# Two chunks of every eighth row merged into one TensorE lot

## The edit

For every eighth row (rows 7, 15, 23, 31 of a half) the two chunks are added before TensorE. `a` is replaced by its sign in the matmul weights, and its size goes into the projections of layer 0 (`AT_scaled`, `b0_scaled`); so the chunks may be added with a sign, sigma = sign(a0) sign(a1) per partition. GpSimd makes the second chunk's 8 signed blocks into a buffer `signed`, one block in each of 8 lots, beginning 11 lots ahead; VectorE makes all 8 blocks of the summed lot, each as a maximum of the first chunk and an addition of the signed block. 120 lots of a turn are left, 8 of them summed. The shares are worked out anew, with other estimated costs, and may now leave GpSimd out of a lot. The semaphore increment `pool_begun` in each lot of GpSimd and the small `memset`s on VectorE (`wait_carrier`, `score_carrier`) go. Some setup buffers share memory with later ones.

```diff
+def summed(t):
+    return t % LOTS_B // EC % SUMMED_EVERY == SUMMED_AT      # 8, 7
+def has_lot(t):
+    return not (summed(t) and t % EC)
+def signed_block(t):
+    for k in SUMMED_LOTS:
+        if 0 <= t - (k - SIGNED_FROM) < BLOCKS:               # 11, 8
+            return k, t - (k - SIGNED_FROM)
+    return None
...
-VECTOR_BLOCK, VECTOR_START, SCALAR_BLOCK, POOL_BLOCK, POOL_START = 2.67, 0.69, 3.57, 4.5, 2.2
+VECTOR_BLOCK, VECTOR_START, SCALAR_BLOCK, POOL_BLOCK, POOL_START, VECTOR_SUMMED, POOL_SIGNED = 2.67, 0.69, 3.57, 4.5, 1.0, 3.92, 5.33
...
+        if signed_block(t):
+            q += POOL_SIGNED
+        if not has_lot(t):
+            share = (0, 0, 0)
+        elif summed(t):
+            share = (BLOCKS, 0, 0)
+            v += BLOCKS * VECTOR_SUMMED
+        else:
+            share = min(((d, BLOCKS - d - a, a) for d in range(1, BLOCKS) for a in range(1, BLOCKS + 1 - d)),
+                        key=lambda share: sorted(costs(share), reverse=True))
...
 # GpSimd, blocks(turn, t)
                 if p == 0:
...
+                    gp.tensor_scalar(U_floor[:, y], U_signed[:, y], sigma_limit[:], None, ALU.min)
+                    gp.tensor_scalar(U_ceiling[:, y], U_signed[:, y], sigma_limit[:], None, ALU.max).then_inc(clamps_ready, 1)
+                if signed_block(t):
+                    k, n = signed_block(t)
+                    order = SUMMED_LOTS.index(k)
+                    if n == 0:
+                        gp.wait_ge(clamps_ready, turn.at(2, y + 1))
+                        taken_place, taken_rnd = ring_place(SUMMED_LOTS[order - 1])
+                        need(gp, by_dve[taken_place], turn.at(ROUNDS, taken_rnd + 1 - (0 if order else ROUNDS)))
+                    at = node(k, n) // SUMMED_EVERY
+                    made = gp.tensor_scalar(signed[:, n], W_signed[:, y], U_ceiling[:, y, at:at + 1], U_floor[:, y, at:at + 1], ALU.min, ALU.max)
+                    if n == BLOCKS - 1:
+                        made.then_inc(signed_ready, 1)
+                if not count:
+                    return
                 need(gp, freed[place], turn.at(ROUNDS, rnd))
-                gp.sem_inc(pool_begun, 1)
...
 # VectorE, one_piece()
+                if summed(t):
+                    if first == 0:
+                        dve.wait_ge(signed_ready, lot["turn"].at(len(SUMMED_LOTS), SUMMED_LOTS.index(t) + 1))
+                    i = node(t, first)
+                    piece = dve.scalar_tensor_tensor(ring[:, place, g, half * N:(half + 1) * N], w, U[:, y, c, i:i + 1],
+                                                     signed[:, first], ALU.max, ALU.add)
...
 # VectorE, pre(), stats(), post()
-                    dve.memset(wait_carrier[:], 0.0)
-                    dve.memset(score_carrier[:], 0.0)
...
 # ScalarE, pre(), evacuate
+                    act.activation(U_signed[:, y], side[y][:, N + SUMMED_AT:2 * N:SUMMED_EVERY], ACT.Identity, bias=sigma_b0[:], scale=sigma[:])
+                    act.activation(W_signed[:, y], W_bank[y][:, N:2 * N], ACT.Identity, scale=sigma[:])
...
 # TensorE, lot()
-                pe.wait_ge(by_dve[place], turn.at(ROUNDS, rnd + 1))
-                pe.wait_ge(by_act[place], turn.at(ROUNDS, rnd + 1))
-                pe.wait_ge(by_pool[place], turn.at(ROUNDS, rnd + 1))
+                for engine, done in ((VECTOR, by_dve), (SCALAR, by_act), (POOL, by_pool)):
+                    if SHARES[t][engine]:
+                        before, per_turn = lots_by(engine, t)
+                        pe.wait_ge(done[place], turn.at(per_turn, before + 1))
...
 # TensorE, body()
-                    if turn.has_main:
+                    if turn.has_main and has_lot(t):
                         lot(turn, t)
```

More of the change, by code:

```diff
@@ L49, with ring_place, last_lot @@
 LOTS = 2 * LOTS_B
+RING = 8
 BLOCKS = GROUPS * NB
-RING = 8
-ROUNDS = LOTS // RING
+SUMMED_EVERY = 8
+SUMMED_AT = SUMMED_EVERY - 1
+SIGNED_FROM = 11
+def summed(t):
+    return t % LOTS_B // EC % SUMMED_EVERY == SUMMED_AT
+def has_lot(t):
+    return not (summed(t) and t % EC)
+LOT_NUMBER = [sum(has_lot(n) for n in range(t)) for t in range(LOTS + 1)]
+SUMMED_LOTS = [t for t in range(0, LOTS, EC) if summed(t)]
+ROUNDS = LOT_NUMBER[LOTS] // RING
+SUMMED_NODES = N // SUMMED_EVERY
+def ring_place(t):
+    return LOT_NUMBER[t] % RING, LOT_NUMBER[t] // RING
+def last_lot(y):
+    return max(t for t in range(y * LOTS_B, (y + 1) * LOTS_B) if has_lot(t))
+def signed_block(t):
[3 more added lines that the diff above has]
+    return None
 LEAD = 3
@@ L93, in stage_costs @@
         put(vector, PRE[h], half, stats=5.5)
-        put(scalar, PRE[h], half, norm=7.7, copy=3.6, evacuate=24)
+        put(scalar, PRE[h], half, norm=7.7, copy=3.6, evacuate=30)
         put(pool, PRE[h], half, stats=20)
@@ L116, in share_blocks, with costs, lots_by @@
     for t in range(LOTS):
-        def ends(share):
+        def costs(share):
             d, g, a = share
[L119 to L125, removed]
+            return (v + VECTOR_START * (1 + d % 2) + d * VECTOR_BLOCK, q + (POOL_START + g * POOL_BLOCK if g else 0.0), s + a * SCALAR_BLOCK)
+        if signed_block(t):
[8 more added lines that the diff above has]
+                        key=lambda share: sorted(costs(share), reverse=True))
+            v, q, s = costs(share)
+        shares.append(share)
+        v += vector[t]
+        q += pool[t]
+        s += scalar[t]
     return shares
 SHARES = share_blocks()
+VECTOR, POOL, SCALAR = range(3)
+def lots_by(engine, t):
+    place = ring_place(t)[0]
+    having = [n for n in range(LOTS) if has_lot(n) and ring_place(n)[0] == place and SHARES[n][engine]]
+    return sum(n < t for n in having), len(having)
 def spare_blocks():
@@ L153, in vector_pieces @@
     left, held = SHARES[t][0], []
+    if summed(t):
+        return [(n, n + 1) for n in range(left)], left - SPARE_BLOCKS[t]
     for _ in range(SPARE_BLOCKS[t]):
@@ L186, in gnn_stack, with __init__ @@
     class Turn:
[L189 to L195, removed]
+        def __init__(self, m):
+            self.m = m
+            self.has_main = m < PAIRS
+            self.has_post = [1 <= m <= PAIRS, self.has_main]
+            self.has_l12 = 1 <= m <= PAIRS
+            self.has_l3 = m >= 2
+            self.pre_next = m < PAIRS - 1
         def at(self, per_turn, more):
-            if self.it is None:
-                return per_turn * self.m + more
-            return self.it * per_turn + (2 * per_turn + more)
+            return per_turn * self.m + more
     def need(eng, sem, value):
-        if isinstance(value, int) and value <= 0:
-            return
-        eng.wait_ge(sem, value)
+        if value > 0:
+            eng.wait_ge(sem, value)
     def run_turns(eng, body):
         for m in range(PAIRS + 2):
-            body(Turn(m=m))
+            body(Turn(m))
     with ExitStack() as ctx:
@@ L232, in gnn_stack @@
         b0_col = sb("b0_col", [P, EC])
+        a_abs = sb("a_abs", [P, EC])
+        a_minus = sb("a_minus", [P, EC])
+        a_sign = sb("a_sign", [P, EC])
+        a_sign_raw = sb("a_sign_raw", [P, EC])
+        b0_scaled = sb("b0_scaled", [P, EC])
         minus_b0 = sb("minus_b0", [P, EC])
-        AT_minus = sb("AT_minus", [P, N])
+        sigma = sb("sigma", [P, 1])
+        sigma_b0 = sb("sigma_b0", [P, 1])
+        sigma_limit = sb("sigma_limit", [P, 1])
+        AT_scaled = sb("AT_scaled", [P, NB, N])
         a_wide = sb("a_wide", [P, EC, P])
@@ L262, in gnn_stack @@
         U_minus = sb("U_minus", [P, 2, EC, N])
+        W_signed = sb("W_signed", [P, 2, N])
+        U_signed = sb("U_signed", [P, 2, SUMMED_NODES])
+        U_floor = sb("U_floor", [P, 2, SUMMED_NODES])
+        U_ceiling = sb("U_ceiling", [P, 2, SUMMED_NODES])
+        signed = sb("signed", [P, BLOCKS, N])
         W = sb("W", [P, 2, EC, N])
@@ L313, in gnn_stack @@
         inv2 = sb("inv2", [P, 4])
+        raw3 = logit2[:].rearrange("p y r n -> p (y r n)")[:, 0:6 * P].rearrange("p (n k) -> p n k", n=3)
+        raw2, rawu = (weight2[:, 0, n].rearrange("p (n k) -> p n k", n=2) for n in range(NB))
+        maskT_tmp = weight2[:, 1]
         h3T = sb("h3T", [P, 2 * N])
@@ L373, in layer3_parts @@
         def layer3_parts(turn, s):
-            if turn.it is not None or turn.m <= PAIRS:
+            if turn.m <= PAIRS:
                 return [(slice(0, 2 * N), slice(0, 2 * NB), R0, R1, turn.at(STEPS, s + 1 - 2 * STEPS),
@@ L476, in blocks @@
                 row, c = divmod(p, EC)
-                place, rnd = t % RING, t // RING
+                place, rnd = ring_place(t)
                 d, count, _ = SHARES[t]
@@ L532, in setup_layer0 @@
                 dve.wait_ge(loaded, 16 * LOADS0)
-                dve.tensor_scalar(a_window[:, :, ROWS - 1:ROWS], a_col[:].unsqueeze(2), 1.0 - NEG_SLOPE0, None, ALU.mult)
+                dve.tensor_scalar(a_minus[:], a_col[:], -1.0, None, ALU.mult)
+                constant(dve.tensor_scalar(a_sign_raw[:], a_col[:], 0.0, 2.0, ALU.is_ge, ALU.mult), 3)
```

(44 more changed lines are left out.)

24 lines of the change are left out of this document (8 added, 16 removed).

## What the kernel has to compute

```python
# layer 0, h = relu(layernorm(x)); W = bias = adj (256 x 256), F = 128
s1 = einsum('bkf,ef->bke', h, W[:, :F])
s2 = einsum('bkf,ef->bke', h, W[:, F:])
pre = s1[:, :, None, :] + s2[:, None, :, :] + b_lin      # (b, 256, 256, 256)
t = where(pre >= 0, pre, 0.2 * pre)
e = einsum('bije,e->bij', t, a) + adj
x = x + sigmoid(einsum('bij,bjf->bif', softmax(e, axis=2), h))
# layer 1: edge gates sigmoid(tgt_i + src_j) * mask, two elu projections
# layer 2: exp(8 tanh(QK'/8)) * adj attention
# layer 3: five steps of a gated update over adj
```

## The kernel as it stood

| | before |
|---|---|
| kernel time, median of 3 runs | 5743.11 us |
| time of the profiled execution | 5721.63 us |
| span of the profile | 5719.8 us |
| PE busy | 5615.9 us (98%) |
| VectorE (DVE) busy | 5103.7 us (89%) |
| ScalarE (ACT) busy | 5157.0 us (90%) |
| GpSimd (POOL) busy | 4247.0 us (74%) |
| chain that ended last | PE 82%, DVE 14%, ACT 2%, issue 1% |

### Its profile

How to read it: one execution, slowest core, us unless ns; L and a number is a source line. 1 busy time by engine, 2 the same in 40 slices (tenths; PEclk the granted TensorE clock), 3 DMA queues, 4 the chain that set the end, 5 groups by cost and what they waited for, 6 DMA issues and landing times.

```text
span 5719.8 us, 122469 instructions
## 1 busy us (share of the span) xinstructions
PE 5615.9 (98%) x40844; PEld 2184.3 (38%) x40844; DVE 5103.7 (89%) x9102; ACT 5157.0 (90%) x13465; POOL 4247.0 (74%) x8806
## 2 busy tenths in 40 slices
PE   8999999999999999999999999999999999999997
PEld 2333333333333333333333333333333333333334
DVE  9999988999989989889999899998999988999983
ACT  8999989999999999989999999998999998899983
POOL 7877777777777777777777777777777777777770
PEclk9999999999999999999999999999999999999998
DMA  0000000000000000000000000000000000000000
GB/s 14 5 3 6 7 7 6 3 6 7 7 6 3 7 6 7 7 2 7 6 7 7 6 3 6 7 7 6 3 7 6 7 7 2 7 6 7 7 5 6
DMA packets 44267, 34.38 MB, mean 6 GB/s; under 512 B 4736, under 2 KB 39552, under 8 KB 43648
## 3 DMA queue, kind: packets, MB, share of 16 engines
q1 hardware_dynamic: 43648, 26.56, 1.5%
HBM read 9.77 MB, written 8.39 MB: 3 GB/s over the span
## 4 chain that ended last, share of the span: by engine, by line
PE 82%; DVE 14%; ACT 2%; issue 1%; POOL 0%; DMA 0%; SPq 0%; POOLq 0%; DVEq 0%
PE S L991 50%; PE R L939 15%; DVE ring L599 10%; PE W L939 5%; PE S L939 4%; PE V L939 3%; PE R L1130 2%; DVE ring L594 2%; ACT ring L790 1%; PE R L1138 1%; DVE half_inv L638 1%; PE S L983 1%; DVE st L648 0%; PE V L1001 0%; DVE OUT L746 0%
## 5 line engine op out<-in xcount | busy, mean ns | idle before, releaser
L488 POOL TENSOR_SCALAR ring<-W,U 128x256 f32<-128x256 f32 x8096 | 3914.7, 503 | 575.0 <-PE S L991 530.7
L790 ACT ACTIVATE ring<-V,U_minus 128x256 f32<-128x256 f32 x10752 | 4100.5, 607 | 2.4 <-issue 1.2
L991 PE MATMUL S<-ring,a_window 128*32 128x512 f32 x32768 | 3702.9, 595 | 54.6 <-POOL ring L488 27.2
L599 DVE TENSOR_TENSOR ring<-U,W 128x512 f32<-128x512 f32 (+1 forms) x3968 | 3555.4, 928 | 34.5 <-ACT V L812 28.8
L991 PEld LDWEIGHTS S<-ring,a_window 128*32 128x32 f32 x32768 | 980.9, 110 | 2481.9 <-issue 2287.6
L594 DVE TENSOR_TENSOR ring<-U,W 128x256 f32<-128x256 f32 x2208 | 894.0, 408 | 0.0
L459 POOL TENSOR_TENSOR minus_mean<-mv,minus_one 128x4 f32<-128x4 f32 (+1 forms) x160 | 31.7, 198 | 759.4 <-DVE mv L655 551.6
L939 PE MATMUL R<-mT,W 128*128 128x512 f32 (+1 forms) x640 | 332.8, 602 | 2.1 <-ACT mT L898 2.1
L939 PE MATMUL R<-AT,h 128*128 128x256 f32 x1260 | 310.4, 390 | 2.7 <-ACT h L910 2.1
L728 DVE SCALAR_TENSOR_TENSOR rh<-tr,h3T 128x512 f32<-128x512 f32 (+1 forms) x165 | 116.9, 708 | 163.4 <-ACT tr L901 161.7
L898 ACT ACTIVATE mT<-R 128x512 f32<-128x512 f32 (+1 forms) x160 | 112.1, 700 | 166.4 <-PE R L939 166.4
(11 more groups left out here) (175 smaller groups left out, 4061.6 us busy)
## 6 DMA issues: line engine op xcount, KB each, us to landing
X<-in_x SPq DMA_DIRECT2D x64, 128.0 KB, 2.1
X_held<-X SPq DMA_DIRECT2D x32, 256.0 KB, 2.3
out<-OUT SPq DMA_DIRECT2D x64, 128.0 KB, 1.9
raw<-in_L_gnn_w_w SPq DMA_DIRECT2D x3, 128.0 KB, 2.3
A<-in_adj SPq DMA_DIRECT2D x1, 256.0 KB, 2.7
Wn<-in_L_gnn_Wn SPq DMA_DIRECT2D x1, 128.0 KB, 2.6
Wm<-in_L_gnn_Wm SPq DMA_DIRECT2D x1, 128.0 KB, 2.5
rawu<-in_L_gnn_u_w SPq DMA_DIRECT2D x2, 64.0 KB, 2.3
```

What stands on the lines that cost most here:

```text
L488: last = gp.tensor_scalar(ring[:, place, g, half * N:(half + 1) * N], W[:, y, c], LARGEST, U[:, y, c, i:i + 1], ALU.min, ALU.max)
L599: piece = dve.tensor_tensor(ring[:, place, g:g + groups].rearrange("p g (h j) -> p g h j", h=NB), u.unsqueeze(3).to_broadcast([P, groups, ...
L790: last = act.activation(ring[:, place, g, half * N:(half + 1) * N], W_scalar[y][:, c * N:(c + 1) * N], ACT.Relu, bias=U_minus[:, y, c, i:i ...
L991: last = pe.matmul(S[y][g * ROWS:(g + 1) * ROWS, :], a_window[:, c, ROWS - 1 - row:2 * ROWS - 1 - row], ring[:, place, g], start=False, st ...
```

## Expected

TensorE was taken to bound the kernel: 6.9 us per turn saved, less some 3.4 us of dearer elementwise work, partly paid back, leaves about 4.4 us, 140 us in all: 5600 us, 8 times in 10 between 5510 and 5700.

## Measured

Change in run time: -0.45%.

The changed kernel took 5713.71 us, the median of 4 runs (5712.18 to 5714.29). The kernel before, with a fourth run added, took 5742.15 us (5728.78 to 5753.63). The ratio is 0.9955, with a 95% interval of 0.9937 to 0.9972: 0.45% faster, where 2.5% was forecast. The gain may be smaller still. In two later sets of runs the kernel before took 5716.37 and 5720.62 us, and the changed kernel, which was run in the first set only, would be 0.05% and 0.12% faster than that.

What follows compares the result with a forecast made beforehand.

Steps and rivals of the forecast that it cites:

- TensorE sets the pace: Where the change acts, TensorE sets the pace: busy for 168.95 us in a turn of 170 us.
- the spacing of TensorE's weight loads: In an unhindered stretch, weight loads of a lot's two passes come 0.43 us apart, so a lot costs TensorE 0.86 us.
- Eight lots fewer are worth 6.9 us per turn, 220 us in all: On TensorE, 8 of 128 lots at 0.86 us leave each turn, all on the path that sets the end.
- The dearer elementwise work costs 3.4 us per turn, part of it paid back, 2.5 net: Single max-and-add blocks cost VectorE 8 us more per turn; spread over three engines, some 3.4 us, partly paid back.
- I keep about 4.4 us per turn, 140 us in all: Net saving per turn after dearer elementwise work, over 32 turns, giving 5600 us.
- a mean slack of 10% on VectorE and 8% on ScalarE: VectorE and ScalarE are 90 and 92% busy and lose some of the rest to dependences, so the saving isn't kept whole.
- The dropped carriers pay part of it back: Dropped GpSimd semaphore steps, carrier instructions and starts of 8 lots repay part of the 3.4 us; no separate size.
- The way to a slower kernel: Summed lots hold VectorE 3.4 us; half the excess absorbed, TensorE stalls 8.3 us per turn: near 5790 us; slower 0.10.

Runs made afterwards that it cites:

- the other split: Changed kernel with GpSimd's estimated start cost put back from 1.0 to 2.2, moving 19 ordinary blocks per turn to VectorE and ScalarE: 5706.94 us, ratio 0.9975.

## Looking back

### Why the prediction was wrong

The main cause of the outcome: the change took 2.1% off the time by making TensorE lighter, and put 1.7% back by dearer work on VectorE and GpSimd. Each was measured alone. With TensorE's matmuls left out for 8 of 128 lots, and everything else as before, the kernel took 0.9791 of its time; with the new elementwise work and as many matmuls as before, it took 1.0171. Multiplied these give 0.9958, beside the 0.9955 measured.

- *TensorE sets the pace.* Right. A rival, that TensorE was not the limit because VectorE and ScalarE never waited for a free place of the ring, was refuted by the 2.1% above. The better sign was the spacing of TensorE's weight loads, 0.86 us per lot with nothing between them, through nearly the whole turn. The Trainium skill, Perfetto Trace Analysis, "Identifying the Most-Contended Engine", warns that TensorE's matmul busy share is no good measure of how near it is to its limit. Here the share did not mislead: it was 98% before the change, where a lighter TensorE did give time, and 95% after it, with 219.7 us of idle time in front of the ring matmuls.
- *Eight lots fewer are worth 6.9 us per turn, 220 us in all.* Far too large, though the mechanism is right. Alone they gave 119 us, 3.7 per turn. In the trace of that run, its fastest execution, the turn was 4.4 us shorter. 0.9 us was lost among lots 0 to 8, and a lot dropped between 28 and 32 gave only 0.3 of its 0.9: TensorE's idle time in front of ring matmuls, where it waits mostly for GpSimd and VectorE, rose from 54.6 to 94.4 us. About 1 us more was lost elsewhere, most of it where TensorE now waits for ScalarE's `h` (26.0 us in all, 0.8 per turn).
- *The dearer elementwise work costs 3.4 us per turn, part of it paid back, 2.5 net.* This term was about 1.7% of 5716 = 98 us, or 3.1 us per turn, so its size was nearly right as a sum. Its derivation wasn't. It was 8 us of VectorE spread over three engines by their mean rates, with nothing for GpSimd. But a signed block takes 0.596 us against 0.507 for an ordinary one, and leaving out seven of eight of them made the changed kernel 1.4% faster, or 2.0% by the length of its turn. VectorE's max-and-add blocks come 0.40 us apart (8 in 3.21 us) against 0.30 for a block in a wide instruction; taking this back, 210 us of VectorE in all, made it 1.65% faster, or 2.1% by the turn.
- *The step that failed* is the sum: "I keep about 4.4 us per turn, 140 us in all". Its first term, the ceiling of 6.9 us taken whole, measured 3.7, and the second, 2.5 us, measured 3.1: of the 3.8 us that were missing, 3.2 lie in the first. Both terms were set against a mean slack of 10% on VectorE and 8% on ScalarE. The waits fall in four stretches, lots 0 to 8, 28 to 32, 72 to 76 and 124 to 128. In and just before the second, VectorE, ScalarE and GpSimd were already busy for 13.79, 14.00 and 14.00 of 14 us before the change, and VectorE was busy for the whole of each of the others. Outside these stretches the turn became 5.3 us shorter, as hoped; inside them it became 4.8 us longer. TensorE's saving there was worth less and the dearer work cost its full price, so 0.47 us per turn was left where 4.4 had been expected. The first two turns, 5.5 and 5.9 us longer, took most of that too. That the turn was read as 170 us, where it is 175.49, and as 1004 ring matmuls, where it has 1024, did no harm: the saving was counted in lots.
- *The dropped carriers pay part of it back.* Hardly: alone they gave 0.14% at most, 8 us, and nothing that the turn in the trace shows.
- *The way to a slower kernel*, in which a summed lot holds VectorE for 3.4 us and the ring absorbs half of the excess, was real in kind and too large in size. VectorE is held for 3.21 us, but TensorE waits for these blocks 68 times in 32 turns, at about 2 of the 8 summed lots. The idle time before ring matmuls rose by 165 us in the whole run, 5 us per turn, not 8.3.

What stays open is how much of VectorE's part comes from the added work, how much from its being done in one piece of 3.21 us, and how much from unchanged steps of VectorE that became longer beside GpSimd (`rh`, by 1.6 us once per turn, just before lots 28 to 32). That the new elementwise work as a whole costs 1.7% is measured; how it divides among these isn't.

### What to carry to other kernels

Where work moves from the limiting engine to others that are 90% busy, look for the stretches in which those are full, and price the move there; the mean slack says little. Split the change into the load taken off one engine and the load put on the others, and run each alone: here two effects of 2.1% and 1.7% stood behind a result of 0.45%. A ceiling of the saving isn't the saving: of 6.9 us per turn TensorE alone gave 3.7. An engine with idle time isn't thereby free: GpSimd had 15% of it, and relieving it still gave 1.4 to 2.0%.

### What the runs showed that was not expected

One step of layer 3 on VectorE, the product `rh`, became three times as long once in nearly every turn, though nothing in it changed. By its tile, the times of one (min/median/max ns), in the kernel before and in the changed one:

```profile
L728 DVE SCALAR_TENSOR_TENSOR rh<-tr,h3T x165: 424/693/930, 329.4 to 5711.7; 128x512 f32<-128x512 f32 x155, 128x256 f32<-128x256 f32 x10
```

```profile
L820 DVE SCALAR_TENSOR_TENSOR rh<-tr,h3T x165: 424/727/2303, 344.8 to 5702.8; 128x512 f32<-128x512 f32 x155, 128x256 f32<-128x256 f32 x10
```

The timeline of the changed kernel shows what it meets:

```profile
1745.04 2.29 DVE L820 SCALAR_TENSOR_TENSOR rh<-tr,h3T 128x512 f32<-128x512 f32 x1 [0.64 <-ACT tr L1002]
...
1745.50 1.28 POOL L577 TENSOR_TENSOR X_shifted<-X,bm_half 128x512 f32<-128x512 f32 x1
```

GpSimd's addition runs within it, and `rh` ends at 1747.33 us, 0.55 us after the addition ends at 1746.78. In the kernel before the same two meet, and the loss falls on GpSimd: `rh` takes 0.84 us, where 0.69 is usual, and the addition 1.73 us in place of 1.28.

```profile
1733.91 0.84 DVE L728 SCALAR_TENSOR_TENSOR rh<-tr,h3T 128x512 f32<-128x512 f32 x1
...
1734.18 1.73 POOL L500 TENSOR_TENSOR X_shifted<-X,bm_half 128x512 f32<-128x512 f32 x1
```

The Trainium skill, GPSIMD Engine Reference, "Specifications", says that GpSimd shares its SBUF interfaces with VectorE and contends with VectorE's instructions that have two SBUF inputs; `rh` has two, and the trace agrees for this pair, at a price of 1.6 us of VectorE per turn shortly before lot 28. Beside GpSimd's blocks for the ring alone `rh` took 0.67 to 1.06 us in the changed kernel. `rh` starts first in both kernels, by 0.27 us before the change and 0.46 us after it, so the order of the starts doesn't tell on which of the two the loss falls; that stays open.

The length of lots 28 to 32 goes with it. In the three kernels where `rh` reaches 2.2 or 2.3 us (the changed one, the one with matmuls issued twice, the other split) these lots take 6.8 to 6.9 us. With most signed blocks left out `rh` takes 1.06 us at most, with the summed lots as wide maxima 1.46, and the lots take 5.60 and 5.20 us. How much of the turn this alone costs wasn't tried.

The kernel before has a rarer case of the same kind. Twice in its trace `diff` on VectorE, a difference of two tensors that usually takes 0.69 us, took 4.32 and 3.89 us. The first of them, with what ran beside it:

```profile
3845.69 7.89 POOL L488 TENSOR_SCALAR ring<-W,U 128x256 f32<-128x256 f32 x14
...
3847.09 4.32 DVE L732 TENSOR_TENSOR diff<-cand,h3T 128x512 f32<-128x512 f32 x1 [0.21 <-ACT cand L907]
...
3852.75 1.08 PE L991 MATMUL S<-ring,a_window 128*32 128x512 f32 x4 [2.87 <-DVE ring L594]
```

The view by stretches just behind it, with the granted clock third from the end:

```profile
3852.00:3859.00 7.00, 6.25 (x22) 1.99 (x26) 7.00 (x13) 4.45 (x12) 3.84 (x7) 0.51 0.00 0
```

TensorE then waited 2.87 us for VectorE (TensorE was busy for 1.88 of the 4 us before 3852 us), and just behind that its granted clock was 0.51 for 7 us, which is about the lower of its two levels (1.2 GHz). That turn took 181.5 us and the other one 178.1, where 175.5 is usual, 8.6 us more together. The changed kernel's trace has no such turn, nor has that of the kernel before without the carriers. It may be why the kernel before varied between 5710 and 5780 us from run to run and the changed kernel by only 2 us. The other executions left no trace, so this isn't shown.
